# Mixing units in full 128-row, 128-column blocks, a two-tile row shift with one loaded matrix, and new issue orders on all engines

## The diff under test

The second product of mix now takes columns 64 to 191 of x_A, so that its output fills 128 rows (the upper 64 repeat columns that the first product has too); the matrices of x_B for it lie in rows 64 to 127 and are zero elsewhere. The products behind the 64-wide projections take all 128 rows: the other half of the weight or of the input is zero. The projection to the low rank of a takes the weights of w and a side by side. The two 64-column halves of low_kw stay as they are. In the layers, a group of two tiles shifts both tiles with one matmul for each shift matrix where neither is the first tile or the restart tile. All tables of places on PE, DVE, ACT and POOL are new; only two parts of PE's are shown.

```diff
@@ -825,12 +825,20 @@
         layer, t0, width = s.groups[q]
         wait("u_updated", at(s.last_item(q)))
         banks.bank0()
-        for a in range(width):
-            t, out = t0 + a, mem.bank0[:, a * W:(a + 1) * W]
-            last = nc.tensor.matmul(out, mem.shift[:, 0, :], src(mem, layer)[:, t, W:P], start=True, stop=(t == s.first))
-            if t > s.first:
-                begins = 2 if not late and t == RESTART else 1
-                last = nc.tensor.matmul(out, mem.shift[:, begins, :], src(mem, layer)[:, t - 1, W:P], start=False, stop=True)
+        def shifted(matrix, first_tile, tiles, a, start, stop):
+            return nc.tensor.matmul(mem.bank0[:, a * W:(a + tiles) * W], mem.shift[:, matrix, :],
+                                    src(mem, layer)[:, first_tile:first_tile + tiles, W:P], start=start, stop=stop)
+
+        restart = not late and t0 <= RESTART < t0 + width
+        if t0 > s.first and not restart:
+            shifted(0, t0, width, 0, True, False)
+            last = shifted(1, t0 - 1, width, 0, False, True)
+        else:
+            for a in range(width):
+                t = t0 + a
+                last = shifted(0, t, 1, a, True, t == s.first)
+                if t > s.first:
+                    last = shifted(2 if not late and t == RESTART else 1, t - 1, 1, a, False, True)
         last.then_inc(sem["f_shifted"], 1)
 
     def values_by_probs(g):
@@ -1429,6 +1437,7 @@
             pool_wait("qk_done", last_item)
             pool_wait("v_done", last_item)
             pool_wait("sims_done", last_item)
+            nc.gpsimd.memset(b.low[0:D, 1, :], 0.0)
             nc.gpsimd.memset(b.xT[:, 0:1], 0.0).then_inc(sem["b_consts"], 1)
             nc.gpsimd.memset(b.ones[:, :], 1.0).then_inc(sem["b_consts"], 1)
 
@@ -1620,7 +1629,7 @@
             for pair in range(3):
                 act_wait(f"b_miu_done_{pair}", u - 1)
         nc.scalar.activation(b.mix[:, u % 2, 0, :], mem.bank12[:, 0:COLS], ACT.Tanh)
-        nc.scalar.activation(b.mix[0:D, u % 2, 1, :], mem.bank12[0:D, 512:512 + COLS], ACT.Tanh) \
+        nc.scalar.activation(b.mix[:, u % 2, 1, :], mem.bank12[:, 512:512 + COLS], ACT.Tanh) \
             .then_inc(sem["b_mix_ready"], 1)
 
     def read_r(u):
@@ -1640,7 +1649,7 @@
         act_wait("b_done_low_a", u + 1)
         if u >= 1:
             act_wait("b_done_gate", u)
-        nc.scalar.copy(b.low[0:D, 1, :], m.projected("low_a")[0:D]).then_inc(sem["b_read_low_a"], 1)
+        nc.scalar.copy(b.low[D:P, 1, :], m.projected("low_a")[D:P]).then_inc(sem["b_read_low_a"], 1)
 
     def read_low_g(u):
         if m.has_output(u):
@@ -1712,7 +1721,7 @@
         wait("b_xm_ready", 2 * (u + 1))
         banks.bank12()
         nc.tensor.matmul(mem.bank12[:, 0:COLS], b.xA[:, 0:P], b.xm[:, :], start=True, stop=True)
-        nc.tensor.matmul(mem.bank12[0:D, 512:512 + COLS], b.xA[:, P:192], b.xm[:, :], start=True, stop=True) \
+        nc.tensor.matmul(mem.bank12[:, 512:512 + COLS], b.xA[:, D:D + P], b.xm[:, :], start=True, stop=True) \
             .then_inc(sem["b_mix_done"], 1)
 
     def miu(pair, u):
@@ -1720,8 +1729,7 @@
         banks.bank3()
         banks.bank4()
         for g in m.kinds_of(pair, u):
-            rows = slice(0, P if g < 4 else D)
-            done = nc.tensor.matmul(m.bank(g), b.xB[rows, g, :], b.mix[rows, u % 2, g // 4, :],
+            done = nc.tensor.matmul(m.bank(g), b.xB[:, g, :], b.mix[:, u % 2, g // 4, :],
                                     start=True, stop=True)
         done.then_inc(sem[f"b_miu_done_{pair}"], 1)
 
@@ -1759,7 +1767,7 @@
     def project_low_a(u):
         x = xd(u, A)
         banks.bank5()
-        nc.tensor.matmul(m.projected("low_a")[0:D], b.w64[:, 2, :], x, start=True, stop=True) \
+        nc.tensor.matmul(m.projected("low_a"), b.w64[:, 1:3, :].rearrange("p q c -> p (q c)"), x, start=True, stop=True) \
             .then_inc(sem["b_done_low_a"], 1)
 
     def project_low_g(u):
@@ -1781,13 +1789,14 @@
         wait("b_read_low_kw", u + 1)
         banks.bank6()
         nc.tensor.matmul(m.projected("k"), b.w128[:, 1, :], x, start=True, stop=False)
-        nc.tensor.matmul(m.projected("k"), b.w128[0:D, 3, :], b.low[0:D, 0, :], start=False, stop=True) \
+        nc.tensor.matmul(m.projected("k"), b.w128[:, 3, :], b.low[:, 0, :], start=False, stop=True) \
             .then_inc(sem["b_done_k"], 1)
 
     def project_gate(u):
         wait("b_read_low_a", u + 1)
+        wait("b_consts", 1)
         banks.bank5()
-        nc.tensor.matmul(m.projected("gate"), b.w128[0:D, 5, :], b.low[0:D, 1, :], start=True, stop=True) \
+        nc.tensor.matmul(m.projected("gate"), b.w128[:, 5, :], b.low[:, 1, :], start=True, stop=True) \
             .then_inc(sem["b_done_gate"], 1)
 
     def project_g(u):
@@ -1802,7 +1811,7 @@
     def decay(u):
         wait("b_read_low_kw", u + 1)
         banks.bank7()
-        nc.tensor.matmul(m.late_bank(), b.w128[D:P, 4, :], b.low[D:P, 0, :], start=True, stop=True).then_inc(sem["b_z_done"], 1)
+        nc.tensor.matmul(m.late_bank(), b.w128[:, 4, :], b.low[:, 0, :], start=True, stop=True).then_inc(sem["b_z_done"], 1)
 
     def square_sums(u):
         wait("b_read_k", u + 1)
@@ orders, TensorE
...
-                (s.group_of, (43, 68, 80, 101, 174, 182, 189, 192), early["shift_rows"]),
-                (later.group_of, (470, 481, 492, 536, 547, 552), late["shift_rows"]),
+                (s.group_of, (47, 68, 81, 103, 173, 182, 190, 193), early["shift_rows"]),
+                (later.group_of, (467, 480, 489, 535, 547, 552), late["shift_rows"]),
...
-                (units, (204, 206, 214, 218), mixing["turn_x"]),
-                (units, (207, 210, 220, 237), mixing["mix"]),
-                (units, (208, 213, 226, 242), mixing["miu_0"]),
-                (units, (209, 217, 231, 244), mixing["miu_1"]),
-                (units, (211, 221, 234, 247), mixing["miu_2"]),
-                (units, (120, 228, 243, 256), mixing["project_r"]),
-                (units, (212, 223, 238, 254), mixing["project_low_kw"]),
-                (units, (215, 233, 248, 258), mixing["project_low_a"]),
-                (units, (121, 227, 241, 255), mixing["project_low_g"]),
-                (units, (222, 235, 251, 265), mixing["project_v"]),
-                (units, (219, 230, 246, 261), mixing["project_k"]),
-                (units, (224, 240, 253, 266), mixing["project_gate"]),
-                (units, (203, 236, 249, 269), mixing["project_g"]),
-                (units, (216, 229, 245, 260), mixing["decay"]),
-                (units, (225, 239, 252, 264), mixing["square_sums"]),
-                (units, (232, 250, 268, 275), mixing["spread_norms"])] + r.tensor(pe, wait, banks), issued)
+                (units, (205, 207, 214, 226), mixing["turn_x"]),
+                (units, (208, 211, 219, 240), mixing["mix"]),
+                (units, (209, 215, 224, 244), mixing["miu_0"]),
+                (units, (210, 218, 230, 247), mixing["miu_1"]),
+                (units, (212, 221, 233, 251), mixing["miu_2"]),
+                (units, (60, 231, 245, 258), mixing["project_r"]),
+                (units, (213, 222, 239, 253), mixing["project_low_kw"]),
+                (units, (220, 236, 249, 262), mixing["project_low_a"]),
+                (units, (9, 225, 241, 257), mixing["project_low_g"]),
+                (units, (223, 238, 254, 267), mixing["project_v"]),
+                (units, (216, 234, 248, 263), mixing["project_k"]),
+                (units, (228, 242, 256, 269), mixing["project_gate"]),
+                (units, (38, 237, 252, 273), mixing["project_g"]),
+                (units, (217, 229, 243, 260), mixing["decay"]),
+                (units, (227, 235, 250, 268), mixing["square_sums"]),
+                (units, (232, 246, 271, 278), mixing["spread_norms"])] + r.tensor(pe, wait, banks), issued)
...
@@ -2999,7 +3008,7 @@
     for n, name in enumerate(("rW", "kW", "vW")):
         w128[:, n] = v[name].T
     for n, name in enumerate(("k_B", "w_B", "a_B", "g_B")):
-        first = D if name == "w_B" else 0
+        first = D if name in ("w_B", "a_B") else 0
         w128[first:first + v[name].shape[0], 3 + n] = v[name]
     vec = np.zeros((P, 10), np.float32)
     vec[:, 0], vec[:, 1], vec[:, 2] = v["x_miu"].ravel(), v["w_miu"].ravel(), v["a_time"].ravel()
@@ -3009,7 +3018,8 @@
     for h in range(HB):
         bonus[h * D:(h + 1) * D, h] = v["x_time"][h]
     for g in range(6):
-        xb[32 * (g % 4):32 * (g % 4) + 32, g] = v["x_B"][g]
+        row = 32 * g if g < 4 else D + 32 * (g - 4)
+        xb[row:row + 32, g] = v["x_B"][g]
     return {"b_w128": w128, "b_oW": v["oW"].T, "b_gA": v["g_A"], "b_vec": vec, "b_bonus_w": bonus, "b_xA": v["x_A"], "b_xB": xb,
             "b_w64": np.stack([v["k_A"], v["w_A"], v["a_A"]], 1),
             "b_gn": np.repeat(np.stack([v["gn_gamma"], v["gn_beta"]])[None], P, 0)}
```

More of the change, by code:

```diff
@@ L2351, in vector @@
         return [
[L2352 to L2358, removed]
@@ L2380, in vector @@
```

(123 more changed lines are left out.)

282 lines of the change are left out of this document (112 added, 170 removed).

## The computation

```python
def shift_token(t):                      # in each layer, twice
    t1, t2 = jnp.split(t, 2, axis=-1)
    t2 = jnp.pad(t2, ((0, 0), (1, 0), (0, 0)))[:, :-1]
    return jnp.concatenate([t1, t2], axis=-1)

# time mixing, C = 128
dx = x_last - x
xm = x + dx * x_miu
mix = jnp.tanh(xm @ x_A).reshape(Bn, Tn, 6, 32)          # x_A is 128 x 192
miu = lambdas + jnp.einsum('btgk,gkc->gbtc', mix, x_B)   # six 32 x 128 matrices
xd = x[None] + dx[None] * miu
r_in, w_in, k_in, v_in, a_in, g_in = xd
v = v_in @ vW.T
r = r_in @ rW.T
g = jnp.tanh(g_in @ g_A) @ g_B                            # 128 wide
w = -jax.nn.softplus(-(w_miu + jnp.tanh(w_in @ w_A) @ w_B)) - 0.5   # 64 wide
k = k_in @ kW.T + jnp.tanh(k_in @ k_A) @ k_B              # 64 wide
a_gate = jax.nn.sigmoid(a_time + a_in @ a_A @ a_B) * 2.0  # 64 wide
# then the recurrence wkv7(r, w, ...), norm and output projection
```

## Baseline

| | |
|---|---|
| time, median of 3 runs | 524.95 us (524.09 to 524.98) |
| profiled execution | 524.83 us, span 523.0 us on core 4 |
| spans of the 8 cores | 517.4, 517.4, 516.7, 516.2, 523.0, 518.0, 518.9, 521.8 us |
| PE, PE weight load busy | 436.1 us (83%), 317.8 us (61%) |
| DVE, ACT, POOL busy | 394.4 us (75%), 311.8 us (60%), 303.3 us (58%) |
| chain that ended last | PE 48%, DVE 26%, issue 6%, ACT 6%, POOL 3% |
| clock by fortieths of the span | 9966779999999999999999556999998999999999 |

### Its profile

The page is one execution under the profiler, slowest core; times in us unless marked ns, Lnnn a source line. Parts: engine busy times, 40 slices in busy tenths (PEclk is TensorE's granted clock), DMA queues, the critical chain, the costliest instruction groups (busy, mean ns, idle before and its releaser), DMA issues.

```text
span 523.0 us, 14449 instructions; the slowest of 8 cores (516.2 to 523.0 us)
## 1 busy us (share of the span) xinstructions
PE 436.1 (83%) x5626; PEld 317.8 (61%) x5626; DVE 394.4 (75%) x1089; ACT 311.8 (60%) x921; POOL 303.3 (58%) x415
## 2 busy tenths in 40 slices
PE   1937477999998899999899778888987799878896
PEld 0636234678775666888566456667654477645785
DVE  3353569997769998849868778997788986689845
ACT  0330037898874898862268874584442897368961
POOL 2613568769266579725335976841576784069740
PEclk9966779999999999999999556999998999999999
DMA  7940011010001000200000000000000110000000
GB/s 221 301 135 1 0 27 35 23 41 18 16 2 41 22 22 21 53 1 1 1 0 2 1 2 4 4 3 6 4 1 13 30 42 13 20 21 23 21 11 26
DMA packets 11124, 16.12 MB, mean 31 GB/s; under 512 B 2352, under 2 KB 6320, under 8 KB 10928
## 3 DMA queue, kind: packets, MB, share of 16 engines
q1 hardware_dynamic: 11056, 15.20, 10.7%
HBM read 8.57 MB, written 0.33 MB: 17 GB/s over the span
## 4 chain that ended last, share of the span: by engine, by line
PE 48%; DVE 26%; issue 6%; ACT 6%; POOL 3%; POOLq 0%; DVEq 0%; ACTq 0%
PE bank L809 7%; PE bank L920 4%; PE bank L887 4%; PE bank L846 3%; PE bank L902 3%; PE bank L789 3%; DVE logits L540 3%; DVE rot_c L588 3%; DVE neg_max L545 2%; ACT sq L705 2%; PE bank L819 2%; PE bank L854 2%; PE bank L880 2%; PE bank L2526 2%; DVE ss L570 2%
## 5 line engine op out<-in xcount | busy, mean ns | idle before, releaser
L755 ACT ACTIVATE probs<-logits,neg_max 128x128 f32<-128x128 f32 x208 | 80.9, 395 | 2.6 <-DVE neg_max L545 2.5
L472 POOL TENSOR_TENSOR rot_c<-rot_c,rot_s 128x1024 f32<-128x1024 f32 x26 | 61.4, 2362 | 17.8 <-DVE rot_s L590 17.8
L455 POOL TENSOR_TENSOR probs<-probs,sums 128x512 f32<-128x512 f32 x52 | 53.7, 1042 | 22.4 <-DVE sums L557 22.3
L809 PE MATMUL bank<-wqkv,hT 128*128 128x512 f32 x104 | 56.9, 674 | 8.1 <-DVE rot_s L590 5.9
L478 POOL TENSOR_TENSOR rot_c<-rot_c,rnorm 128x1024 f32<-128x1024 f32 x26 | 49.5, 1905 | 10.5 <-ACT rnorm L734 9.7
L705 ACT ACTIVATE sq<-bank 128x1024 f32<-128x1024 f32 x26 | 26.5, 1020 | 43.7 <-PE bank L809 43.6
L920 PE MATMUL bank<-hnT,w 128*128 128x256 f32 (+1 forms) x168 | 38.6, 369 | 3.5 <-DVE rot_s L590 2.6
L755 ACT ACTIVATION_READ_ACCUMULATOR probs<-logits,neg_max 128x1 f32 x208 | 40.0, 193 | 0.0
L540 DVE TENSOR_TENSOR logits<-bank,mask 128x512 f32<-128x512 f32 x52 | 35.4, 680 | 4.3 <-PE bank L902 3.9
L545 DVE TENSOR_REDUCE neg_max<-logits 128x4 f32<-128x512 f32 x52 | 35.7, 686 | 1.8
L809 PEld LDWEIGHTS bank<-wqkv,hT 128*128 128x128 f32 x104 | 19.9, 210 | 27.6 <-issue 17.9
(11 more groups left out here) (297 smaller groups left out, 1136.5 us busy)
## 6 DMA issues: line engine op xcount, KB each, us to landing
v<-v SPq DMA_DIRECT2D x48, 128.0 KB, 2.3
wqkv<-in_wqkv_dram SPq DMA_DIRECT2D x1, 1536.0 KB, 13.9
rope_raw<-in_rope_dram SPq DMA_DIRECT2D x1, 1024.0 KB, 8.4
w<-in_w_dram SPq DMA_DIRECT2D x1, 682.0 KB, 13.0
a_x<-in_x_own_dram SPq DMA_DIRECT2D x2, 256.0 KB, 4.3
x_res<-in_x_ring_dram SPq DMA_DIRECT2D x1, 512.0 KB, 9.6
wo<-in_wo_dram SPq DMA_DIRECT2D x1, 512.0 KB, 14.8
a_weights<-in_a_w_dram SPq DMA_DIRECT2D x1, 448.0 KB, 4.6
```

Of the source, the lines that this page charges most:

```text
L455: nc.gpsimd.tensor_tensor(f.probs[:, g % 4, heads], f.probs[:, g % 4, heads], f.sums[:, g % 4, 1, heads].unsqueeze(2).to_broadcast([P, H / ...
L472: nc.gpsimd.tensor_tensor(f.rot_c[:, g % 2], f.rot_c[:, g % 2], f.rot_s[:, g % 2], ALU.add).then_inc(sem["rot_summed"], 1)
L755: last = nc.scalar.activation(f.probs[:, g % 4, h, :], f.logits[:, g % 2, h, :], ACT.Exp, bias=f.neg_max[:, g % 4, h:h + 1], accum_out=f.s ...
L809: last = nc.tensor.matmul(mem.bank12[:, a * 512:(a + 1) * 512], f.hT[:, c0:c0 + P], mem.wqkv[:, s.layer(g), a * 512:(a + 1) * 512], start= ...
```

## Timing with the edit

The kernel now needs 3.6% less time.

The changed kernel takes 505.89 us against 524.81 us before it, ratio 0.9639 with a 95% interval of 0.9620 to 0.9658: 18.9 us faster. The prediction had said 520.0 us, with a range of 513.5 to 526. The 505.89 us are the median of four executions, one of which was in the slower state (533.27 us, four cores at a clock of 0.85 to 0.91), and the ratio counts the other three alone (505.37 to 506.20 us).

A forecast was written before the change was run, and what follows sets the result against it. The prediction took TensorE to set the pace at first in the mixing units, holding the chain for about two units and again in the last. 524.95 - 4 (blocks) - 0.5 (row shift) - 0.5 (orders) gave 520.0 us, range 513.5 to 526.

The forecast's parts named there:

- new orders of issue: New instruction orders on the engines: the prediction could not read them from the profile rows and gave them 0.5 us.
- full blocks: Mixing units: six 64-row or 64-column products become full blocks, saving about 7 us of TensorE time, 4 us on the path.
- row shift: Two-tile shift: drops 12 matmuls, 24 passes, saving about 2 us of TensorE busy time, 0.5 us on the path.
- Price of a change of shape: TensorE in the mixing units: each change between 64-row and 128-row pairs costs about 0.2 us.
- The strongest rival: New orders prolong TensorE's half clock (10 us costs about 5) or add recurrence bank waits: 527 us; slower 0.18.

## Afterwards

### Why the prediction was wrong

**The main cause.** The kernel became 18.9 us faster (524.81 to 505.89 us), and 15.2 us of it are the new orders of issue: with them alone, old blocks and old row shift, it took 509.42 us (ratio 0.9718, 0.9686 to 0.9751). The prediction gave 0.5 us for them, as it could not read them from the profile. That term is the step that failed. The other two, full blocks and row shift, were forecast at 4.5 us together and measured 2.7 and 1.4 us, 4.1 together; that their sum is so close is luck, as one was too large and the other too small.

**Full blocks: right in kind, somewhat too large.** The prediction took up to 0.4 us of TensorE time for each product of 64 rows or columns, 7 us in all, and 4 us of that on the path. Put into the kernel before by themselves, the full blocks took 6.7 us off TensorE's busy time in mixing and recurrence and 2.7 us off the time (521.97 us; 0.8 to 3.6 us by the interval); the stretch from the first mix to the first transpose of the late layers fell by 3.5 us, and TensorE's idle time in it rose by 3.3 us. With the new orders and the new row shift in place, putting the old blocks back cost 2.1 us by the medians (507.99 to 505.89 us), while the stages of the profiled executions show nearly nothing (0.1 us from the first mix to the late layers); what the blocks are worth there stays open.

**Price of a change of shape: as said.** The prediction charged 0.2 us for each change between full blocks and blocks of 64 rows. The passes of the trace at full clock bear this out, and show that it falls in two places. From the start of a 256-column pass to the next it is 0.216 us; where the shape changes it is 0.309 us, and from the first pass behind the change to the second again 0.320 us, also when both of these are full 128-row passes (0.267 us when they have 64 columns). That is 0.09 and mostly 0.10 us. With 128 columns it is 0.202 and 0.166 us in place of 0.111. A 64-row pair behind another 64-row pair takes no more than a full one (0.216 us between its passes), so it is the change that costs, and a lone 64-row pair pays for two. The Trainium skill, TensorEngine Tiling (Array Packing), section Key Properties, says that "Changing tiling mode (not just tile) drains the TensorE"; the trace agrees as far as each change shows a delay, here 0.2 us. In a profiled execution these changes number 268 before and 224 after (85 rows or columns count as full; passes between them and 128 show no delay). The full blocks alone bring them to 237: 31 fewer, at 0.2 us 6 us, beside 6.7 us of busy time measured.

**Row shift: right in kind, too small.** Forecast 0.5 us on the path. Added to the new orders it is worth 1.4 us by the medians (509.42 to 507.99 us), with intervals that overlap; the early layers became 1.2 us shorter on all eight cores. Each group of two tiles that takes the new form saves two of four matmuls in front of work that VectorE waits for.

**Clock: the fear pointed the wrong way.** The strongest rival was that the new orders would lengthen the time that TensorE runs at half clock (granted clock 0.50), at 5 us for every 10 us more of it. It became shorter, and it is cheaper than that: the one stretch of 31 to 34 us at half clock in mixing and recurrence became 10 to 21 us in the changed kernel. What that is worth by itself can be read from cores of one execution of the changed kernel, which run the same program. Two cores with 10.2 us at half clock took 112.5 us from the first mix to the late layers, four with 20.5 us took 114.3 to 115.2 us: about 2 us for 10 us. (The same two cores then had 6.8 us at half clock in the late layers, which the four had not, and lost 1.5 us there.) The new orders alone cut 10 to 14 us of half clock, so of the 8.6 us that they save in mixing and recurrence some 2 to 3 us may be the clock (an estimate from those cores). That it is no more shows in three cores of a kernel with all new orders but those of the late layers: with 27.3 us at half clock they took 116.3 to 116.6 us, cores of the kernel before with 30.7 us took 122.5 to 124.3, so 3.4 us less of it went with 6 us or more of the gain. The full blocks alone cut 11 us of half clock in the mean of the cores (32 to 22), and the stretch shrank by 3.5 us in all.

**What the orders did.** In the profiled executions (means of the cores) the new orders alone took 4.0 us from the early layers, 8.6 us from mixing and recurrence, 1.4 us from the late layers. VectorE has nearly the same work (394.5 and 395.1 us in the whole kernel); its idle time went down from 124.1 to 109.8 us. Between the last low-rank projection of the mixing and the last spreading of the norms it fell from 6.6 to 2.0 us, and in the recurrence from 7.7 to 4.2 us. On the core that I followed, GpSimd had waited 19.6 us in mixing and recurrence for interpolated inputs from VectorE, with recurrence work behind it in its static order; with the new orders it waited 7.9 us and made its first product of the recurrence 6.2 us earlier. From the second tile of the recurrence on, every tile was 7 to 10 us earlier. That these waits of GpSimd are what held the recurrence back is read from the trace; no run moved them alone.

**Where orders don't add up.** With only the early layers in the new order the fifth group of their outputs came 4 us earlier, as with all new orders, but only 0.9 us of it was left at the end of the stage, and the time was 522.74 us. With everything but the early layers new, mixing and recurrence gained 6.7 us, and the early layers lost 2.9 us: 518.67 us. The two gains of 1.9 and 5.7 us make 7.6; all orders together give 15.2. The missing half lies at the join, where the last steps of the layers and the first of the mixing share the four engines: the half orders lose 3 us of the early layers' gain there, or make early layers and mixing units 4.6 us longer than before. With the late layers' own order left as it was the time stayed (509.62 us), though not for lack of a gain: on cores with the same clock in the late layers their own order is worth 0.9 to 1.5 us, but with it every core had 3.4 or 6.8 us at half clock there. Whether the order brings this on is open.

**What the profile before could have said.** In mixing and recurrence it showed 17 us of idle time on TensorE and 23 us on VectorE in 123 us, and no engine was full. Of VectorE's 22.9 us the new orders closed 9.5. TensorE's idle time fell by 3.9 us only; the other 4.7 us of the 8.6 were busy time, which the same passes need less of with fewer changes of shape (254 for 268) and a shorter half clock. So VectorE, whose work stayed within 1 us (100.3 and 101.2 us), showed the room, and TensorE's idle time did not bound it. The prediction read only the cost of what the blocks change, and took the order for nearly neutral. What stays open: which engine's order matters most. Orders of single engines were not tried, and each engine's order was made to fit those of the others.

### What to carry to other kernels

Where static orders on several engines change, look for room first: stages in which no engine is full. The idle time there of an engine whose busy time depends neither on the clock nor on neighbours is a first estimate of the most that can be gained, and a forecast that gives such a change nothing needs a reason for that. A part of a new order, spliced into the old one, is a poor measure of the whole, as the joins between stages lose what the parts gain. Matmuls of 64 rows between matmuls of 128 cost 0.2 us at each change of shape, about 0.4 us for a lone one; filling them up with zeros takes that away, but here it gave a sixth of what the orders gave.

### What the runs showed of the hardware

- A change between full and 64-row matmuls costs in two places. With 256 columns it is 0.309 us in place of 0.216 us from the last pass of the old shape to the first of the new, and 0.320 us in place of 0.216 us from that first pass to the second. A lone full product between 64-row ones pays the same as a lone 64-row product between full ones (0.63 us each, in place of 0.43).
- The start of the kernel, the same program up to the first transpose of the early layers, took from 51.6 to 56.5 us on the 8 cores of one execution of the changed kernel. Until then the cores at 51.6 and 51.7 us had been 8.6 us at half clock, those at 56.5 us 18.6 and 21.9 us. In this execution the difference is still there at the end (498.5 us for the first two, 503.6 and 504.4 us for the others). It is not always so: in the kernel before, cores that started in 51.8 and 52.2 us ended at 518.0 and 518.9 us, and one that started in 54.5 us at 517.4 us.
- A shorter half clock was worth little here: full blocks alone cut that stretch from 32 to 22 us in the mean of the cores, and the kernel gained 0.4%, the saved changes of shape included.
